# The order of the prologue of a graph-attention kernel: P turned ahead of Q, and where the edge sort and the bias columns stand

## The chip, the cores and the metric

The kernel runs on one core of a Trainium2 chip. The metric is the device time of one execution in microseconds. Its engines are TensorE (PE in the profile; PEld is its weight loads), VectorE (DVE), ScalarE (ACT), GpSimd (POOL) and SyncE (SP), which here only issues transfers.

## The reference, cut to what matters

```python
def _L0_gnn_ref(x, adj, alpha, w, d, fc_w, fc_b):
    x0 = x
    h = einsum('bnd,ed->bne', x, fc_w) + fc_b
    alph = sigmoid(alpha)[:, None]
    w_eff = w * clip(d, 0, 1) @ w.T
    for _ in range(8):                       # dt = 1/8
        f = alph * 0.5 * (adj @ h - h) + h @ w_eff - h + x0
        h = h + dt * f
    return h

def _L1_gnn_ref(H, W_lin, W_val, a, W_out, A0, src, dst):
    Xq, Xv = heads(H @ W_lin.T), heads(H @ W_val.T)          # 4 heads of 32
    e = einsum('behd,hd->beh', leaky_relu(Xq[:, src] + Xq[:, dst], 0.2), a)
    e = e + log(A0[src, dst] + 1e-8)
    attn = softmax of e over the edges of each src
    return (sum over edges of attn * Xv[:, dst], per src) @ W_out.T

x = layernorm(x + _L0_gnn_ref(x, adj, ...))
x = layernorm(x + _L1_gnn_ref(x, ..., adj, src, dst))
```

x is 16 x 512 x 128 in float32, adj 512 x 512, and there are 256 edges.

## The kernel before

One step of the first layer is h -> P h + h Q + dt x with P = (1 - dt) I + dt/2 alph (adj - I) and Q = dt w_eff. Since P works from the left and Q from the right, the eight steps are a polynomial: a sum over k = 0 to 8 of P^k x R_k, and a bias part with P^k applied to ones. It is taken in "baby" steps (P x, P^2 x) and "giant" steps (P^3), so the kernel needs P transposed, P squared and P cubed (p1, p2, p3, each split into a high fp32r part h and a low part l), Q up to its eighth power (qp) and R_k made of them. A product of two split matrices takes three fp32r passes: high-high, high-low, low-high (passes).

The batch of 16 is worked in four passes of four (c = 0 to 3, b = 0 to 3 within one). Everything is ordered by hand: each engine has one written queue, and semaphores tie the queues together. Pass 0 (head) also holds the prologue, which is what the change touches:

- SyncE loads w, fc_w, the four row tiles of adj (into pn), x of the first four batches, the edge lists and the weights.
- VectorE (L1056 to L1071) scales the first two tiles of pn by half_c and adds the diagonal to all four (diagonal, L1053); ScalarE scales the third and fourth (L506, L510). Each finished tile is turned by TensorE into the psum tile yps (turn_p, L711). VectorE also clips d and copies w transposed (wt) and w times d (wtd).
- TensorE makes Q from wtd and wt (L717), Q^2 (L721), Q^3 and Q^4 (L725), Q^5 to Q^8 (L855); ScalarE copies each out into qp (L508, L512, L590, L593), and the next product waits for that copy (q_product, q_copied).
- P's own high and low halves as left factors are pnh and pnl (they lie in y2h and y2l): GpSimd splits tiles 0 and 1 (L432, L434), ScalarE and VectorE tiles 2 and 3 (L588, L1328). P transposed comes out of yps as p1h (ScalarE, L517) and p1l (VectorE, L1075).
- VectorE splits x of batch 0 into xh and xl (L1318, L1320), GpSimd the later ones (split_x, L385, L387).
- baby(c, b, j) is the left product for batch b with p1 (j = 1) or p2 (j = 2), 12 products (L767); its output is copied out as kth and ktl (L527, L1187). power(2) and power(3) are the squaring and cubing, 48 products each into yps (L699).
- rank_edges (L1081 to L1094) ranks the edges by source on VectorE and writes 0/1 matrices: perm (edge to place) and rep (rows of src and dst values). Once all of the left products of batches 0 and 1 are through, TensorE sorts with them: two columns per tile (att <- small,tv), then the nine bias columns qp[i] @ b (L889), then the rows (att <- tv, 128 x 256). edge_index (L1100 to L1113) copies these out, c_cols (the bias columns times binomials) among them.
- make_r (L1154, L1160) forms R_k on VectorE; rights(c, b, p) multiplies kth and ktl by it into yps.
- ScalarE loads a function table three times: for Exp at the start, for Ln in pass 0 (L647), and for Exp ahead of the first softmax, in pass 1 (L568).

Float32 operands that are not marked fp32r make each product two matmul records; fp32r ones make one. Records of both kinds are written f32 in the rows.

Of the kernel before, what the change touches and what calls it, by code (L numbers as in the profile page):

```python
# [35 lines left out]
P = 128  # L36
# [9 lines left out]
def graph_kernel(nc, x, adj, alpha, w, d, fc_w, fc_b, W_lin, W_val, a, W_out, src, dst, out):  # L46
# [22 lines left out]
    with ctx:  # L69
# [72 lines left out]
        perm = edge_ops[:, N:N + ET * E].rearrange("p (t r) -> p t r", t=ET)  # L142
        rows_f = edge_ops[:, 2 * N:2 * N + 2 * E]
        rep = edge_ops[:, 3 * N:3 * N + 2 * ET * P].rearrange("p (s t q) -> p s t q", s=2, t=ET)
        heads = rep.rearrange("q s t e -> q (s t) e")

# [58 lines left out]
        pn_hi_pool = sem("pn_hi_pool")  # L205
# [154 lines left out]
        def _(pool):  # L360
# [65 lines left out]
            def body(c, attend):  # L426
                head = not attend
                if head:

                    for t in range(PAIRS):  # L430
                        pool.wait_ge(pn_ready, t + 1)
                        pool.tensor_copy(pnh[:, t, :], pn[:, t, :]).then_inc(pn_hi_pool, 1)  # L432
                        pool.wait_ge(pn_hi_pool, t + 1)
                        pool.tensor_tensor(pnl[:, t, :], pn[:, t, :], pnh[:, t, :].bitcast(F32), ALU.subtract).then_inc(pn_lo, 1)  # L434

                    pool.wait_ge(x_lo, 1)
# [56 lines left out]
        def _(act):  # L493
# [199 lines left out]
        def _(pe):  # L693
# [829 lines left out]
```

## Time and profile before

| | us |
|---|---|
| three timed runs | 426.17, 422.43, 422.94 (median 422.94) |
| the profiled execution | 421.42 |
| its span, first to last instruction | 419.6 |
| TensorE busy | 388.0 (92%) |
| VectorE, ScalarE, GpSimd busy | 255.8, 145.0, 121.0 |
| mean granted clock of TensorE | 0.978 of full |

The busy times are sums over the whole span and say nothing on who waits for whom; the chain that ended last does. Within the first pass the granted clock is full but for one stretch around 55 us.

### The profile page before, as it was taken

The page shows a single profiled execution, that of the slowest core. Times are in us where ns is not written, and L with a number is a line of the kernel's source. Part 1 is how long each engine was busy: PE and PEld are TensorE (multiplying, and loading weights), DVE is VectorE, ACT ScalarE, POOL GpSimd, SP SyncE. Part 2 cuts the span into 40 slices and gives each one's busy share as a digit, 9 for nine tenths or more (in the row PEclk, how much of TensorE's full clock was granted, in tenths as well). Part 3 has the DMA queues.
Part 4 walks back from the last instruction along what each step waited for, and adds up shares of the span by engine and source line. Part 5 has one row for each costly group of instructions (what it writes and reads, how often), then busy time and mean ns, then how long its engine had stood idle before and what let it go on. Part 6 is the DMA issues. An engine that isn't in the chain of part 4 may idle for free.

```text
span 419.6 us, 5448 instructions
## 1 busy us (share of the span) xinstructions
PE 388.0 (92%) x1968; PEld 333.0 (79%) x1968; DVE 255.8 (61%) x727; ACT 145.0 (35%) x312; POOL 121.0 (29%) x159
## 2 busy tenths in 40 slices
PE   3999999999999999979999999999999999988840
PEld 3778898899888998968889989788899888766730
DVE  7958737355585334794675348846734487575863
ACT  3512312221215243322244544223355333054162
POOL 6101030030023500052648100745380002183045
PEclk9999989999999999999999999999999999999985
DMA  8100000300002300601444103434241030106024
GB/s 223 34 2 0 2 0 0 102 1 2 0 0 102 100 2 0 195 7 54 73 125 122 31 27 87 139 80 85 89 126 51 0 107 20 50 5 98 1 75 126
DMA packets 26943, 24.54 MB, mean 58 GB/s; under 512 B 2978, under 2 KB 20260, under 8 KB 26916
## 3 DMA queue, kind: packets, MB, share of 16 engines
q1 hardware_dynamic: 23348, 17.90, 13.7%
q0 software_dynamic: 2752, 6.29, 7.3%
q8 instruction: 15, 0.25, 0.2%
q10 hardware_dynamic: 816, 0.00, 0.1%
q14 instruction: 12, 0.10, 0.1%
HBM read 15.28 MB, written 8.91 MB: 58 GB/s over the span
## 4 chain that ended last, share of the span: by engine, by line
PE 75%; DVE 15%; ACT 4%; POOL 3%; issue 1%; DMA 1%; SPq 0%; DVEq 0%; POOLq 0%; ACTq 0%
PE yps L699 23%; PE left L767 21%; PE left L789 15%; PE att L699 7%; DVE tv L1229 3%; PE att L755 2%; POOL rstd L399 2%; ACT r L534 1%; PE att L796 1%; PE yps L1008 1%; DVE smg L1296 1%; DVE tv L1223 1%; DVE y L1204 1%; DMA r<-in_adj_dram 1%; DVE y2l L1195 1%
## 5 line engine op out<-in xcount | busy, mean ns | idle before, releaser
L699 PE MATMUL yps<-rh,kth 128*128 128x384 f32 x192 | 65.8, 343 | 0.0
L699 PE MATMUL yps<-rl,kth 128*128 128x384 f32 x192 | 64.6, 337 | 0.0
L699 PE MATMUL yps<-rh,ktl 128*128 128x384 f32 x192 | 64.6, 336 | 0.0
L1195 DVE TENSOR_TENSOR y2l<-yps,y2h 128x256 fp32r<-128x256 f32 x32 | 13.5, 423 | 52.0 <-ACT y L550 51.8
L1187 DVE TENSOR_TENSOR ktl<-left,kth 128x512 fp32r<-128x512 f32 x32 | 22.1, 689 | 36.6 <-ACT kth L527 36.6
L385 POOL CAST xh<-xraw 128x512 fp32r<-128x512 f32 x15 | 9.8, 652 | 112.7 <-DMA xraw<-in_x_dram 90.4
L549 ACT ACTIVATE y2h<-yps 128x256 fp32r<-128x256 f32 x32 | 12.3, 384 | 73.4 <-PE yps L699 73.2
L699 PEld LDWEIGHTS yps<-rh,kth 128*128 128x128 f32 x192 | 36.4, 190 | 0.7 <-issue 0.2
L699 PEld LDWEIGHTS yps<-rl,kth 128*128 128x128 f32 x192 | 36.4, 189 | 0.5
L699 PEld LDWEIGHTS yps<-rh,ktl 128*128 128x128 f32 x192 | 36.3, 189 | 0.0
L527 ACT ACTIVATE kth<-left 128x512 fp32r<-128x512 f32 x32 | 19.0, 594 | 40.0 <-PE left L767 40.0
L399 POOL TENSOR_TENSOR rstd<-moment,nhalf 128x8 f32<-128x8 f32 (+1 forms) x20 | 28.6, 1431 | 2.5 <-POOL moment L397 0.8
L396 POOL TENSOR_TENSOR moment<-moment,eps 128x8 f32<-128x8 f32 (+1 forms) x20 | 4.8, 242 | 79.5 <-DVE moment L1262 75.6
L534 ACT ACTIVATE y<-y,shift,rstd 128x128 f32<-128x128 f32 x44 | 17.8, 483 | 26.9 <-POOL shift L401 26.9
L789 PE MATMUL left<-sh,p3h 128*128 128x512 f32 x64 | 25.6, 400 | 0.4
L767 PE MATMUL left<-p1h,xh 128*128 128x512 f32 x64 | 25.7, 402 | 0.2 <-DVE p1l L1075 0.2
L789 PE MATMUL left<-y2h,p3h 128*128 128x512 f32 x64 | 25.6, 400 | 0.2
L767 PE MATMUL left<-p2h,xh 128*128 128x512 f32 x64 | 25.7, 401 | 0.0
L767 PE MATMUL left<-p1h,xl 128*128 128x512 f32 x64 | 25.1, 393 | 0.0
L767 PE MATMUL left<-p1l,xh 128*128 128x512 f32 x64 | 25.0, 391 | 0.0
L767 PE MATMUL left<-p2h,xl 128*128 128x512 f32 x64 | 25.0, 391 | 0.0
L789 PE MATMUL left<-sl,p3h 128*128 128x512 f32 x64 | 25.0, 391 | 0.0
(297 smaller groups left out, 937.7 us busy)
## 6 DMA issues: line engine op xcount, KB each, us to landing
xraw<-in_x_dram SPq DMA_DIRECT2D x16, 256.0 KB, 4.0
x_rows<-y SPq DMA_DIRECT2D x12, 256.0 KB, 2.2
r<-x_rows SPq DMA_DIRECT2D x3, 1024.0 KB, 8.2
out_dram<-r SPq DMA_DIRECT2D x12, 256.0 KB, 2.3
u_rows_d<-tv SPq DMA_DIRECT2D x6, 256.0 KB, 2.1
r<-in_adj_dram SPq DMA_DIRECT2D x4, 256.0 KB, 3.9
out_dram<-xraw SPq DMA_DIRECT2D x4, 256.0 KB, 2.3
r<-u_rows_d,small POOLq DMA_INDIRECT x12, 5.5
```

Source lines behind the costliest of these rows:

```text
L385: pool.tensor_copy(xh[:, b % 2, :, :], xraw[:, :, b * D:(b + 1) * D]).then_inc(x_hi, 1)
L399: pool.tensor_tensor(rstd[:, k, ts, :], var, nhalf[:, 0:n, :], ALU.pow).then_inc(ln_rstd[k], n)
L527: act.activation(kth[:, b % 2, j, :], left[(j - 1) % 2][:, :], ACT.Copy).then_inc(left_hi, 1)
L534: ins = act.activation(tiles[:, t, cols], (tiles[:, t, cols] if bank is None else bank[:, cols]), ACT.Identity, bias=shift[:, k, t, b:b + ...
L549: act.activation(y2h[:, 2 * p:2 * p + 2, b * D:(b + 1) * D], ps[:, :, 2 * D:3 * D], ACT.Copy)
L699: mm = pe.matmul(out_ap, l, r, start=(i == 0), stop=(i == len(todo) - 1))
L755: mm = pe.transpose(xt_bank(b)[:, t * P:(t + 1) * P], xraw[:, t, b * D:(b + 1) * D], ident[:, :])
L767: mm = pe.matmul(ps[:, :], l, r, start=(m == 0 and i == 0), stop=(m == NT - 1 and i == 2))
L789: mm = pe.matmul(ps[:, :], l, r, start=(m == 0 and i == 0), stop=(m == NT - 1 and i == 2))
L1187: dve.tensor_tensor(ktl[:, b % 2, j, :], left[(j - 1) % 2][:, :], kth[:, b % 2, j, :].bitcast(F32), ALU.subtract).then_inc(left_free, 1)
L1195: dve.tensor_tensor(y2l[:, rows, cols], ps[:, :, 2 * D:3 * D], y2h[:, rows, cols].bitcast(F32), ALU.subtract)
L1229: ins = dve.tensor_tensor_scan(vv[:, b, :], same[:, :], vv[:, b, :], 0.0, ALU.mult, ALU.add)
```

## The change

Five edits, all in the prologue and pass 0:

1. TensorE turns all four tiles of P first and makes Q only then; VectorE accordingly does both of its tiles of pn before it touches d and w. Q^2 stands behind the first baby product, Q^3 and Q^4 behind the first tile of P squared, Q^5 to Q^8 behind the second. ScalarE's copies of them move along, and the copy of f (into r_k(8)) stands behind P's low halves on VectorE.
2. GpSimd waits for x's low half of batch 0 ahead of its two tiles of pnh and pnl, instead of behind them; its low halves have a semaphore of their own (pn_lo_pool), and the first tile of P squared waits for each k apart, where the squaring waited for all four.
3. perm and rep are written as fp32r into gh and gl (perm_r, rep_r), and the row sort uses them so; the two-column sort still reads perm as float32.
4. The nine bias columns are made in att[1] between the second and third tile of P cubed; VectorE copies them out in a function c_columns behind make_r, and the second transposition of x waits for that (c_copied), behind batch 1's first baby product.
5. ScalarE takes one element's Exp right behind the Ln in pass 0, and the table load of pass 1 is no longer there.

```diff
@@ names
-        perm = edge_ops[:, N:N + ET * E].rearrange("p (t r) -> p t r", t=ET)
+        perm_r = gh[:, 0, :].rearrange("p (t r) -> p t r", t=ET)
+        rep_r = gl[:, 0, :].rearrange("p (s t q) -> p s t q", s=2, t=ET)
@@ GpSimd, body
+                    pool.wait_ge(x_lo, 1)
                     for t in range(PAIRS):
...
-                        pool.tensor_tensor(pnl[:, t, :], pn[:, t, :], pnh[:, t, :].bitcast(F32), ALU.subtract).then_inc(pn_lo, 1)
-
-                    pool.wait_ge(x_lo, 1)
+                        pool.tensor_tensor(pnl[:, t, :], pn[:, t, :], pnh[:, t, :].bitcast(F32), ALU.subtract).then_inc(pn_lo_pool, 1)
@@ ScalarE
-            act.wait_ge(adj_loaded[2], 16)
-            act.activation(pn[:, 2, :], pn[:, 2, :], ACT.Copy, scale=half_c[:, 2:3]).then_inc(pn_scaled, 1)
-            act.wait_ge(q_product, 1)
-            act.activation(qp[:, 1, :], att[1][:, 2 * D:3 * D], ACT.Copy, scale=DT).then_inc(q_copied, 1)
-            act.wait_ge(adj_loaded[3], 16)
-            act.activation(pn[:, 3, :], pn[:, 3, :], ACT.Copy, scale=half_c[:, 3:4]).then_inc(pn_scaled, 1)
-            act.wait_ge(q_product, 2)
-            act.activation(qp[:, 2, :], att[1][:, 3 * D:4 * D], ACT.Copy).then_inc(q_copied, 1)
+            for t in range(PAIRS, NT):
+                act.wait_ge(adj_loaded[t], 16)
+                act.activation(pn[:, t, :], pn[:, t, :], ACT.Copy, scale=half_c[:, t:t + 1]).then_inc(pn_scaled, 1)
...
                     power_hi(0, p1h)
+                    act.wait_ge(q_product, 1)
+                    act.activation(qp[:, 1, :], att[1][:, 2 * D:3 * D], ACT.Copy, scale=DT).then_inc(q_copied, 1)
                     for t in range(PAIRS, NT):
                         act.wait_ge(pn_ready, t + 1)
                         act.activation(pnh[:, t, :], pn[:, t, :], ACT.Copy).then_inc(pn_hi, 1)
+                    act.wait_ge(q_product, 2)
+                    act.activation(qp[:, 2, :], att[1][:, 3 * D:4 * D], ACT.Copy).then_inc(q_copied, 1)
...
                     act.activation(log_c, a_edge, ACT.Ln, bias=log_eps).then_inc(logs, 1)
+                    act.activation(small[:, 94:95], ones[:, 0:1], ACT.Exp)
@@ TensorE
-            turn_p(0)
+            for n in range(NT):
+                turn_p(n)
             pe.wait_ge(wt_ready, 1)
             pe.matmul(att[1][:, 2 * D:3 * D], wtd, wt, start=True, stop=True).then_inc(q_product, 1)
-            turn_p(1)
-            turn_p(2)
-            pe.wait_ge(q_copied, 1)
-            pe.matmul(att[1][:, 3 * D:4 * D], qp[:, 1, :], qp[:, 1, :], start=True, stop=True).then_inc(q_product, 1)
-            turn_p(3)
-            pe.wait_ge(q_copied, 2)
-            pe.wait_ge(f_copied, 1)
-            pe.matmul(att[0][:, 0:2 * D], qp[:, 2, :], flat(qp[:, 1:3, :]), start=True, stop=True).then_inc(q_product, 1)
@@ TensorE, body, behind baby(c, 0, 1, p1h, p1l, 0)
+                    pe.wait_ge(q_copied, 1)
+                    pe.matmul(att[1][:, 3 * D:4 * D], qp[:, 1, :], qp[:, 1, :], start=True, stop=True).then_inc(q_product, 1)
+                    power(2, p1h, p1l, range(1), True)
+                    pe.wait_ge(q_copied, 2)
+                    pe.wait_ge(f_copied, 1)
+                    pe.matmul(att[0][:, 0:2 * D], qp[:, 2, :], flat(qp[:, 1:3, :]), start=True, stop=True).then_inc(q_product, 1)
+                    power(2, p1h, p1l, range(1, 2))
...
-                    pe.wait_ge(pn_lo, NT)
-                    power(2, p1h, p1l)
+                    power(2, p1h, p1l, range(2, NT))
...
-                    power(3, p2h, p2l)
+                    power(3, p2h, p2l, range(2))
                     pe.wait_ge(m_copied, 1)
+                    pe.wait_ge(bias_loaded, 16)
+                    for i in range(K):
+                        mm = pe.matmul(att[1][:, i:i + 1], qp[:, i, :], b_c, start=True, stop=True)
+                    mm.then_inc(c_product, 1)
+                    power(3, p2h, p2l, range(2, NT))
                     turn_x(c, 0)
-                    turn_x(c, 1)
...
                 baby(c, 1, 1, p1h, p1l)
+                if head:
+                    pe.wait_ge(c_copied, 1)
+                    turn_x(c, 1)
...
-                        mm = accumulate(att[1][:, s * E:(s + 1) * E], [(rep[:, s, t, :], perm[:, t, :]) for t in range(ET)])
+                        mm = accumulate(att[1][:, s * E:(s + 1) * E], [(rep_r[:, s, t, :], perm_r[:, t, :]) for t in range(ET)])
@@ VectorE, new
+            def c_columns():
+                dve.wait_ge(c_product, 1)
+                for k in range(K):
+                    col = STEPS - k
+                    for i in (ROW(k // BABY) + k % BABY, ROW(k // BABY) + BABY + k % BABY)[0:1 if k < BABY else 2]:
+                        ins = dve.tensor_scalar(c_cols[:, i:i + 1], att[1][:, col:col + 1], float(comb(STEPS, k)), None, ALU.mult)
+                link(ins)
+                dve.sem_inc(c_copied, 1)
```

TensorE's order in the prologue before, from the transposition of w and fc_w to the first baby product (r is pn, y holds w, Q and R; att, left and yps are psum):

```order
L706 MATMUL att<-ident,y 128x128 x2
L711 MATMUL yps<-ident,r 128x128 x4
L717 MATMUL att<-y 128x128
L711 MATMUL yps<-ident,r 128x128 x8
L721 MATMUL att<-y 128x128
L711 MATMUL yps<-ident,r 128x128 x4
L725 MATMUL att<-y 128x256
L767 MATMUL left<-p1h,xh 128x512
```

The same place in the changed kernel:

```order
L708 MATMUL att<-ident,y 128x128 x2
L713 MATMUL yps<-ident,r 128x128 x16
L720 MATMUL att<-y 128x128
L769 MATMUL left<-p1h,xh 128x512
L769 MATMUL left<-p1l,xh 128x512
```

Two of the three products of Q's powers have left this stretch, and Q itself stands behind all sixteen transposes. VectorE's order in the same place, before, from the first scaled tile of pn to P's low halves:

```order
L1058 TENSOR_SCALAR r<-r,small 128x512
L1053 SCALAR_TENSOR_TENSOR r<-ident,small,r 128x128
L1064 TENSOR_SCALAR small<-small 128x1
L1066 COPY y<-att 128x128
L1067 TENSOR_SCALAR y<-y,small 128x128
L1058 TENSOR_SCALAR r<-r,small 128x512
L1053 SCALAR_TENSOR_TENSOR r<-ident,small,r 128x128 x3
L1071 COPY y<-att 128x128
L1318 CAST xh<-xraw 128x512
```

And in the changed kernel:

```order
L1069 TENSOR_SCALAR r<-r,small 128x512
L1064 SCALAR_TENSOR_TENSOR r<-ident,small,r 128x128
L1069 TENSOR_SCALAR r<-r,small 128x512
L1064 SCALAR_TENSOR_TENSOR r<-ident,small,r 128x128
L1074 TENSOR_SCALAR small<-small 128x1
L1076 COPY y<-att 128x128
L1077 TENSOR_SCALAR y<-y,small 128x128
L1064 SCALAR_TENSOR_TENSOR r<-ident,small,r 128x128 x2
L1333 CAST xh<-xraw 128x512
```

The second tile has moved ahead of d and w, and the copy of f is gone from here. TensorE's order where the edges are sorted, before, from the last product of batch 1 to the first right-hand product:

```order
L767 MATMUL left<-p2h,xl 128x512
L881 MATMUL att<-ident,y 128x128 x3
L699 MATMUL att<-small,tv 128x2 x4
L889 MATMUL att<-small,y 128x1 x9
L699 MATMUL att<-tv 128x256 x4
L699 MATMUL yps<-rh,kth 128x384
```

And in the changed kernel:

```order
L769 MATMUL left<-p2h,xl 128x512
L896 MATMUL att<-ident,y 128x128 x3
L701 MATMUL att<-small,gh 128x2 x4
L701 MATMUL att<-gh,gl 128x256 x4
L701 MATMUL yps<-rh,kth 128x384
```

The nine one-column products (eighteen pieces on the chip) are gone from here, and the row sort reads gh and gl.

## Rows read from the trace of the kernel before

**Rows 1.** The page, the chain that ended last by engine.

```profile
PE 75%; DVE 15%; ACT 4%; POOL 3%; issue 1%; DMA 1%; SPq 0%; DVEq 0%; POOLq 0%; ACTq 0%
```

**Rows 2.** The chain that ended last in order of time, 0 to 175 us: start, us, what.

```profile
12.64 3.00 PE left L767 x12
...
28.27 0.86 PE att L860 x2
...
49.11 0.33 PE att L881 x3
49.44 0.79 PE att L699 x8
50.23 2.01 PE att L889 x18
...
172.73 0.42 ACT smf L568
```

**Rows 3.** The diagonals' line: times in ns, min/median/max.

```profile
L1053 DVE SCALAR_TENSOR_TENSOR r<-ident,small,r x4: 340/523/1237, 5.7 to 8.7; 128x128 f32<-128x128 f32 x4
```

**Rows 4.** VectorE in order of time, 7 to 11 us: start, us, engine, line, operation.

```profile
7.23 2.12 DVE L1053 SCALAR_TENSOR_TENSOR r<-ident,small,r 128x128 f32<-128x128 f32 x3
...
9.47 1.36 DVE L1318 CAST xh<-xraw 128x512 fp32r<-128x512 f32 x1
```

**Rows 5.** GpSimd in order of time, 6 to 11 us.

```profile
6.81 1.51 POOL L434 TENSOR_TENSOR y2l<-r,y2h 128x512 fp32r<-128x512 f32 x1
8.54 0.67 POOL L432 CAST y2h<-r 128x512 fp32r<-128x512 f32 x1 [0.22 <-DVE r L1053]
9.29 1.27 POOL L434 TENSOR_TENSOR y2l<-r,y2h 128x512 fp32r<-128x512 f32 x1
```

**Rows 6.** ScalarE in order of time, at 6.7, 89 and 170 us.

```profile
6.70 0.72 ACT L506 ACTIVATE r<-r,small 128x512 f32<-128x512 f32 x1 [3.28 <-DMA r<-in_adj_dram]
...
89.18 0.39 ACT L549 ACTIVATE y2h<-yps 128x256 fp32r<-128x256 f32 x1 [3.92 <-PE yps L699]
...
169.75 1.28 ACT L568 ACT_TABLE_LOAD   x1
```

**Rows 7.** TensorE in order of time, 8 to 16 us.

```profile
8.53 1.97 PE L711 MATMUL yps<-ident,r 128*128 128x128 f32 x8 [0.88 <-DVE r L1053]
...
10.71 1.06 PE L711 MATMUL yps<-ident,r 128*128 128x128 f32 x4
...
15.48 1.02 PE L855 MATMUL att<-y 128*128 128x512 f32 x2
```

**Rows 8.** VectorE in order of time, 16 to 24 us.

```profile
16.31 0.69 DVE L1187 TENSOR_TENSOR ktl<-left,kth 128x512 fp32r<-128x512 f32 x1 [0.33 <-ACT kth L527]
...
23.85 0.17 DVE L1168 TENSOR_TENSOR avh<-u,avh 128x4 fp32r<-128x4 f32 x1
```

**Rows 9.** VectorE in order of time, softmax of pass 1 and of pass 2.

```profile
178.37 1.48 DVE L1298 TENSOR_TENSOR sme<-smf,smg 128x256 f32<-128x256 f32 x1
...
260.83 0.42 DVE L1298 TENSOR_TENSOR sme<-smf,smg 128x256 f32<-128x256 f32 x1
```

**Rows 10.** TensorE in order of time, 52 to 55 us.

```profile
52.10 2.83 PE L699 MATMUL att<-tv 128*128 128x256 f32 x8
54.36 0.88 PE L699 MATMUL yps<-rh,kth 128*128 128x384 f32 x1
```

**Rows 11.** TensorE in order of time, in the tail.

```profile
392.75 0.28 PE L699 MATMUL yps<-attn_l,headrow 128*128 128x256 f32 x1
...
393.46 0.28 PE L699 MATMUL yps<-attn_l,headrow 128*128 128x256 f32 x1
```

**Rows 12.** Two stretches: us, TensorE busy (instructions), granted clock, DMA share, GB/s.

```profile
53.06:56.48 3.42, 3.42 (x11) 0.50 0.00 0
54.36:57.00 2.64, 2.64 (x11) 0.60 0.00 0
```

**Rows 13.** The transposes' line from 8.70 to 12.10: busy, weight loads, clock, DMA.

```profile
8.70:12.10 3.40, 2.85 (x12) 2.26 (x12) 1.00 1.00 219
```

More of the change, by code:

```diff
@@ L713, in turn_p, with power @@
                         mm.then_inc(pow_ready, 1)
-            turn_p(0)
+            for n in range(NT):
+                turn_p(n)
             pe.wait_ge(wt_ready, 1)
             pe.matmul(att[1][:, 2 * D:3 * D], wtd, wt, start=True, stop=True).then_inc(q_product, 1)
-            turn_p(1)
-            turn_p(2)
-            pe.wait_ge(q_copied, 1)
-            pe.matmul(att[1][:, 3 * D:4 * D], qp[:, 1, :], qp[:, 1, :], start=True, stop=True).then_inc(q_product, 1)
-            turn_p(3)
-            pe.wait_ge(q_copied, 2)
-            pe.wait_ge(f_copied, 1)
-            pe.matmul(att[0][:, 0:2 * D], qp[:, 2, :], flat(qp[:, 1:3, :]), start=True, stop=True).then_inc(q_product, 1)
-            def power(n, ph, pl, tiles=range(NT)):
+            def power(n, ph, pl, tiles=range(NT), first=False):
                 pe.wait_ge(pow_lo, NT * (n - 1))
@@ L731, in power @@
                     cols = slice(t * P, (t + 1) * P)
-                    accumulate(yps[:, t, :], [q for k in range(NT) for q in passes(
-                        pnh[:, k, cols], pnl[:, k, cols], ph[:, k, :], pl[:, k, :])]).then_inc(pow_ready, 1)
+                    for k in range(NT):
+                        if first and t == 0:
+                            if k < PAIRS:
+                                pe.wait_ge(pn_lo_pool, k + 1)
+                            else:
+                                pe.wait_ge(pn_lo, k - PAIRS + 1)
+                        for i, (l, r) in enumerate(passes(pnh[:, k, cols], pnl[:, k, cols], ph[:, k, :], pl[:, k, :])):
+                            mm = pe.matmul(yps[:, t, :], l, r, start=(k == 0 and i == 0), stop=(k == NT - 1 and i == 2))
+                    mm.then_inc(pow_ready, 1)
             def u_step(s, ph, pl):
@@ L882, in body @@
                     pe.wait_ge(keys_ranked, 1)
-                    pe.wait_ge(bias_loaded, 16)
                     for r in range(ET):
-                        accumulate(att[0][:, 3 * D + 2 * r:3 * D + 2 * r + 2],
-                                   [(perm[:, t, r * P:(r + 1) * P], cols_f[:, t::2]) for t in range(ET)])
-                    for i in range(K):
-                        col = 3 * D + 2 * ET + i
-                        mm = pe.matmul(att[0][:, col:col + 1], qp[:, i, :], b_c, start=True, stop=True)
+                        mm = accumulate(att[0][:, 3 * D + 2 * r:3 * D + 2 * r + 2],
+                                        [(perm_r[:, t, r * P:(r + 1) * P].bitcast(F32), cols_f[:, t::2]) for t in range(ET)])
                     mm.then_inc(w_turned, 1)
@@ L1061, in _ @@
                 diagonal(t)
[L1062 to L1067 removed]
+            dve.wait_ge(gnn_loaded, 48)
+            link(dve.tensor_scalar(d_c, d_c, 0.0, 1.0, ALU.max, ALU.min))
+            dve.wait_ge(w_turned, 1)
+            link(dve.tensor_copy(wt, att[0][:, 0:D]))
+            dve.tensor_scalar(wtd, wt, d_c, None, ALU.mult).then_inc(wt_ready, 1)
             for t in range(PAIRS, NT):
@@ L1101, in edge_index @@
                                   wh[:, :, :].rearrange("p i e -> p (i e)").bitcast(F32), ALU.subtract)
-                for k in range(K):
-                    col = 3 * D + 2 * ET + STEPS - k
-                    for i in (ROW(k // BABY) + k % BABY, ROW(k // BABY) + BABY + k % BABY)[0:1 if k < BABY else 2]:
-                        dve.tensor_scalar(c_cols[:, i:i + 1], att[0][:, col:col + 1], float(comb(STEPS, k)), None, ALU.mult)
                 link(dve.tensor_copy(sorted_c, att[0][:, 3 * D:3 * D + 2 * ET].rearrange("p (t s) -> p t s", t=ET)))
@@ L1321, in body @@
                     power_lo(0, p1h, p1l)
+                    for t in range(PAIRS, NT):
+                        dve.wait_ge(pn_hi, t - PAIRS + 1)
+                        dve.tensor_tensor(pnl[:, t, :], pn[:, t, :], pnh[:, t, :].bitcast(F32), ALU.subtract).then_inc(pn_lo, 1)
+                    dve.tensor_copy(r_k(STEPS), att[0][:, D:2 * D]).then_inc(f_copied, 1)
                     dve.tensor_copy(qp[:, 0, :], ident[:, :])
@@ L1325, in body @@
                     dve.tensor_copy(ident_r[:, :], ident[:, :])
-                    for t in range(PAIRS, NT):
-                        dve.wait_ge(pn_hi, t - PAIRS + 1)
-                        dve.tensor_tensor(pnl[:, t, :], pn[:, t, :], pnh[:, t, :].bitcast(F32), ALU.subtract).then_inc(pn_lo, 1)
                     baby_lo(c, 0, 1)
@@ L1333, in body @@
                     link(ins)
-                    dve.wait_ge(pn_lo, NT)
+                    dve.wait_ge(pn_lo, PAIRS)
+                    dve.wait_ge(pn_lo_pool, PAIRS)
                     dve.memset(urows, 0.0)
@@ L1340, in body @@
                     make_r()
+                    c_columns()
                     power_lo(2, p3h, p3l)
```

14 lines of the change are left out of this document (4 added, 10 removed).

## The prediction

> **What bounds the kernel now.** I read the page first: TensorE makes up 75% of the chain that ended last [rows 1]. Then the chain in order of time, which shows where: from the first baby product at 12.64 us TensorE's own work makes up the whole chain of the first pass, with the matrix squarings, the bias columns and the sort of the edge rows in it [rows 2]. Up to 12.64 the chain runs through VectorE, which turns adj into P, and TensorE, which transposes it. In passes 1 to 3 the chain leaves TensorE for the softmax, but that stretch starts at TensorE's transposes and moves with it. So I count what the change takes off or puts on TensorE's line up to about 57 us, and look at each moved job only for whether it comes late.
>
> **Prologue: P ahead of Q.** VectorE's four diagonals took 0.34 us at the least and 1.24 at the most [rows 3]. The long one is the second: it starts at 7.23 and GpSimd's subtraction of the first low half runs from 6.81 to 8.32 [rows 4, 5]; the cast of x at 9.47 (1.36 us) lies beside GpSimd's second subtraction, 9.29 to 10.56, in the same way. The change lets GpSimd start only once x's low half is done, so both stalls go. The same seven VectorE operations then end at 7.23 + 0.35 = 7.6 instead of 8.5, and the other two diagonals follow at 7.95 and, when ScalarE has scaled the fourth tile (0.72 us behind the third, which it starts at 6.70 [rows 6]), at about 8.5. TensorE's transposes, 0.23 us apart there (8 in 1.97 [rows 7]), are then bound by themselves: the third tile from 8.0, the fourth from 8.9. Before, the fourth started at 10.71 and the first baby product 1.93 later. VectorE in that time casts x without the stall (0.5 at most, an estimate: its last 0.28 lay behind GpSimd's end at 10.56) and subtracts (0.69 by the same size [rows 8]), to 9.7, before it is wanted for P's low half. So the product starts at 8.9 + 1.93 = 10.9, 1.75 earlier.
>
> Not all of it stays. By their durations these early operations run at the 1.2 GHz level, though the profile shows 1.00 for the clock there: the same fp32 transposes are 0.23 apart at 8.5 us and three take 0.33 in all at 49 us [rows 2]. By 12.64 the engine has risen, as 12 products then take 2.84 to the next job at 15.48 [rows 7]. If the rise comes at the same time as before, the 1.75 us won are worked at half rate, and 0.87 stays; if it comes with the earlier start, all of it. I take **-1.2** (bounds -0.9 and -1.75; a later rise is a rival).
>
> **Q's powers go behind the first product.** They were done while TensorE waited for P's low half; now they stand on its line at full clock. The second power is two pieces of 128 columns, 0.22 by the 0.11 of a transposed tile; the next two powers are two pieces of 256 columns, half of the 0.86 that two pieces of 512 take [rows 2], 0.43. **+0.65**, in full, since no wait of TensorE stands there in which they could be done; it would be less (down to 0) only if TensorE waited there for a low half anyway.
>
> **GpSimd late with two low halves.** It starts at 9.7 and needs 2.0 to 2.2 for a cast and a subtraction (8.54 to 10.56 [rows 5]), so the second is there at 13.8 to 14.1. TensorE wants it 0.22 + 0.68 us after the first baby product ends, at 14.9 if that ends at about 14. VectorE's own two (third and fourth) may wait their turn behind GpSimd, as its subtraction in the softmax took 1.48 beside GpSimd and 0.42 alone [rows 9]; they then end at 14.4 and 15.7 and are wanted at 15.6 and 16.3. **0**, bounds 0 and +0.6.
>
> **Edge ranks and P squared's low half.** ScalarE takes the first baby product out only after Q's third and fourth powers, so VectorE starts on it 3 us later relative to TensorE: with E the end of that product, at E + 4.5. From there to the staged columns it took 16.31 to 24.02, 7.7 us [rows 8]. The first low tile of P squared is then ready at E + 12.8, and the product that reads it stands at E + 0.22 + 10.9 + 0.43 + 0.86 + 1.7 = E + 14.1 (10.9 are 48 products 0.227 apart, 1.7 and 0.86 the two-piece products of 512 columns [rows 2]). Cover of 1.3 us, **0**; each us of delay past it costs a us.
>
> **Bias columns.** The 18 pieces take 2.01 us of the chain before [rows 2] and as much in the middle of P cubed: **0** for moving. They wait for VectorE's copies out of the same bank, which need 3 to 4 us after the second baby product, and two tiles of P cubed (5.4 us) stand ahead of them. VectorE writes the columns after the R blocks, about 3 us before TensorE asks for them with the second transposition of x. Its low halves of P cubed come 1 us later; they are next read by the first right-hand product, 4 us on.
>
> **Sort in fp32r.** The product by the 0/1 rows took 8 pieces, from 52.10 to the start of the first right-hand product at 54.36: 2.26 us [rows 10]. In fp32r it is four instructions of 256 columns; that shape runs 0.118 apart in the tail (six steps from 392.75 to 393.46 [rows 11]). 4 x 0.118 = 0.47. **-1.8** (at 1.2 GHz 0.9 would be left: -1.4).
>
> **The clock behind it.** From 49.2 to 52.1 the engine had only products of one or two columns [rows 2], and the granted clock fell inside the sort; from 54.36 to 57.00 it was 0.60 in the mean, so 2.64 x 0.40 = 1.06 us were lost [rows 12]. After the change the thin stretch there is 0.33 of transposes and 0.8 of two-column products; the other 2.0 us are twelve away. I take the fall as gone: **-1.05**, with 0 as the other bound, since an ordinary execution of before need not have it.
>
> **The exponential's table.** Load number two of pass 0 moves from 169.75, where it lasted 1.28 and ended at 171.03, while the exponential waited for VectorE until 172.73 [rows 2, 6]. It was hidden. In pass 0 the next job of ScalarE came after 3.92 us of idleness [rows 6], which covers a load of 1.28 and a one-element operation. **0** on both sides. The copy of diagonal work, of f, and of the identity on VectorE changes places only among jobs with slack.
>
> **Sum.** -1.2 + 0.65 - 1.8 - 1.05 = **-3.4 us**. From the profiled execution's 421.42 (span 419.6) that gives 418.0. That execution lies 1.5 below the median of the three timed runs, 422.94; the same difference from there is **419.5 us**, 0.8% less. I forecast that number. One per cent, 4.2 us, is about what a measurement of this kernel can tell from no change, as the three runs spread over 3.7 us.
>
> **Rivals.**
>
> A. The clock falls amid P cubed instead. For it: 2.0 us of one-column products did stand in the stretch after which it fell before [rows 2], and now they are in one piece between dense work. Against it: before, they had 0.8 us of two-column products and three transposes at their side. A fall there lasts about as long as the one before, from 53.06 to 56.48 at 0.50 [rows 12], and costs half of 3.4: +1.7, so 421.2. Chance 0.18.
>
> B. The clock rises later in the prologue. With all four tiles turned first, TensorE does nothing but transposes up to the product of W at 10 us, and stands still for half a us before the baby product. The only climb that the trace shows whole ran from the first dense piece at 52.10 [rows 10] to 56.5, 4.4 us. From 10.9 that is 15.3: 4.4 us at half rate, and the product ends at 10.9 + 4.4 + (2.84 - 2.2) = 15.9 where it ended at 15.48. The first term is then +0.45 instead of -1.2: 421.1. Against it: in the 3.4 us from 8.70 to 12.10 TensorE had 2.85 of transposes [rows 13] and was fast at 12.64. Chance 0.1.
>
> The Trainium skill (TensorE: Matmul & The Clock Gate, PE-mode transpose) says that transposes don't count as activity for the clock gate in the same way; by that rule this would be the usual outcome, but the trace of before disagrees, since the clock had risen after 2.85 us of them in 3.40.
>
> C. Slower than before: the first squaring is worked at 1.2 GHz. Same place, but without a climb while TensorE's dense work is cut by waits for low halves from GpSimd and VectorE. Each us at half rate costs 0.5, so the saving of 3.4 us is used up when the low level lasts 6.8 us longer than I take it, to about 19 us. At 21 us it would be 424. The waits are at most 0.6 us by the row work above, which speaks against it. Chance 0.05.
>
> D. The change doesn't reach the chain in full, or it does and luck adds. In the softmax of pass 1 GpSimd's split of x fell on VectorE's product (1.48 against 0.42 [rows 9]), which cost about 1.4 us of chain; it may fall otherwise, as in pass 2, where nothing stood beside it: 418.1. Chance 0.1. The reverse, that ordinary runs lacked the slow clock at 53 to 56 us and only -2.35 remains, gives 420.6 and belongs to the forecast's spread.
>
> **Numbers.** Forecast 0.57 (418.3 to 420.8), A 0.18, B 0.10, C 0.05, D 0.10. The range goes from 417.1 (D with the whole of the first term) to 422.3 (A or B with the upper bounds of the waits), and leaves out C and some of both ends. Faster by over 1% means under 418.7: D and a fifth to a third of the forecast, 0.28. Slower by over 1% means over 427.2: only the far end of C, 0.04. The same 0.68.
>
> **What the changed profile would show.** Second diagonal near 0.35 us and no stalled cast; first baby product at 10.9; no idle TensorE before the first squaring's second block; 18 one-column pieces at about 37 us; four pieces for the sort at 0.12 each; the right-hand products at full clock; two table loads side by side at 83 us less the gain, none in pass 1; and TensorE's pieces from 60 us on all 3.4 us earlier. Wrong would be a clock below 1 between 37 and 45 us, products 0.43 apart after 13 us, or a wait ahead of the second baby product.

## The result, and the profile after

Four runs of each kernel on one chip: 417.87 us (417.47 to 418.69) against 422.69 (421.89 to 426.17), ratio 0.9885, 95% interval 0.9847 to 0.9924. That is 1.6 us below the forecast of 419.5 and inside its range; it is just over the 1% that the forecast put at 0.28. A later repetition (10 runs against 21, below) gave 419.38 us, ratio 0.9945 [0.9919, 0.9972]. So the change is worth 2.3 to 4.8 us, and the two results meet only at 0.992. The profiled execution took 417.55 us, 3.87 less than the one before; its span is 415.8 (before 419.6), its mean granted clock 0.982.

The chain that ended last in the changed kernel, in order of time: start, us, what. An x12 counts TensorE's records, called pieces below. It answers to [rows 2].

```profile
6.17 3.26 PE yps L713 x13
...
10.09 0.70 DVE p1l L1084
...
10.93 3.38 PE left L769 x12
14.30 0.22 PE att L857 x2
...
17.30 0.43 PE att L861 x2
...
28.56 2.77 PE left L769 x12
...
36.77 1.90 PE att L876 x18
...
50.65 0.33 PE att L896 x3
50.97 1.37 PE att L701 x12
52.34 6.24 PE yps L701 x36
58.59 2.77 PE left L769 x12
```

The first baby product starts at 10.93 (forecast 10.9, before 12.64). Q's powers stand on TensorE's line (0.22 and 0.43). The bias columns lie in P cubed at 36.77, and the piece behind the sort's products begins at 58.59, where the same piece before began at 61.94: 3.35 earlier, against a sum of 3.4.

The diagonals' line and VectorE in order of time (start, us, engine, line, operation), as in [rows 3, 4]:

```profile
L1064 DVE SCALAR_TENSOR_TENSOR r<-ident,small,r x4: 351/352/352, 5.8 to 8.3; 128x128 f32<-128x128 f32 x4
```

```profile
8.59 0.42 DVE L1333 CAST xh<-xraw 128x512 fp32r<-128x512 f32 x1
...
12.49 1.76 DVE L1339 TENSOR_TENSOR y2l<-r,y2h 128x512 fp32r<-128x512 f32 x1
```

GpSimd, which stood beside them in [rows 5]:

```profile
9.80 0.61 POOL L435 CAST y2h<-r 128x512 fp32r<-128x512 f32 x1 [6.39 <-DVE xl L1335]
...
12.41 1.29 POOL L437 TENSOR_TENSOR y2l<-r,y2h 128x512 fp32r<-128x512 f32 x1
```

All four diagonals take 0.35 and the cast of x 0.42, where 1.24 and 1.36 stood. The stall has moved to VectorE's third low half of P (1.76 beside GpSimd's 12.41), where TensorE doesn't wait for it.

TensorE at the first baby product and at the sort, for [rows 7, 10]; the bracket is the idle time before:

```profile
9.86 0.64 PE L720 MATMUL att<-y 128*128 128x128 f32 x2
10.93 0.76 PE L769 MATMUL left<-p1h,xh 128*128 128x512 f32 x1 [0.44 <-DVE p1l L1084]
11.49 0.52 PE L769 MATMUL left<-p1l,xh 128*128 128x512 f32 x1
11.85 0.39 PE L769 MATMUL left<-p1h,xl 128*128 128x512 f32 x1
...
51.62 0.72 PE L701 MATMUL att<-gh,gl 128*128 128x256 f32 x4
52.18 0.34 PE L701 MATMUL yps<-rh,kth 128*128 128x384 f32 x1
```

The sort is 0.56 from its start to the next product. The first two baby pieces are 0.56 and 0.36 apart and the later ones 0.23: the clock rose inside the first 0.9 us. The clock over the stretch of [rows 12]:

```profile
49.00:57.00 8.00, 8.00 (x51) 1.00 0.01 2
```

ScalarE, for [rows 6]: two table loads side by side, and then still 2.40 us of idleness.

```profile
80.32 1.28 ACT L648 ACT_TABLE_LOAD   x1
...
81.93 1.28 ACT L649 ACT_TABLE_LOAD   x1
...
85.83 0.39 ACT L546 ACTIVATE y2h<-yps 128x256 fp32r<-128x256 f32 x1 [2.40 <-PE yps L701]
```

The softmax of pass 1, for [rows 9]. GpSimd's cast of the next x starts at 174.51. Before, all three products of VectorE there were stretched beside GpSimd (0.82, 1.48 and 0.71); now the first takes 0.42 and only the other two are long:

```profile
174.62 0.83 DVE L1313 TENSOR_TENSOR sme<-smf,smg 128x256 f32<-128x256 f32 x1
175.48 1.37 DVE L1314 TENSOR_TENSOR attn_l<-sme,attn_h 128x256 fp32r<-128x256 f32 x1
```

### The profile page after: what moved, and what is told of

It is laid out like the page before. It is cut to its first block, busy times and chain, and to the rows that moved or that the text cites. A ratio compares the mean times of both kernels' runs of the same rounds, so it can differ in the third digit from the quotient of the medians.

```text
span 415.8 us, 5443 instructions
## 1 busy us (share of the span) xinstructions
PE 385.1 (93%) x1964; PEld 330.4 (79%) x1964; DVE 256.3 (62%) x727; ACT 144.9 (35%) x313; POOL 121.6 (29%) x159
## 4 chain that ended last, share of the span: by engine, by line
PE 75%; DVE 15%; ACT 4%; POOL 3%; issue 1%; DMA 1%; SPq 0%; DVEq 0%; POOLq 0%; ACTq 0%
PE left L769 21%; PE yps L701 18%; PE left L791 15%; PE att L701 6%; PE yps L734 5%; DVE tv L1244 3%; PE att L757 2%; POOL rstd L401 2%; ACT r L531 2%; PE att L798 1%; PE yps L1019 1%; DVE smg L1311 1%; DVE tv L1238 1%; DVE y L1219 1%; DMA r<-in_adj_dram 1%
## 5 line engine op out<-in xcount | busy, mean ns | idle before, releaser
L769 PE MATMUL left<-p1h,xh 128*128 128x512 f32 x64 | 26.1, 407 | 0.4 <-DVE p1l L1084 0.4
L769 PE MATMUL left<-p2h,xh 128*128 128x512 f32 x64 | 25.8, 403 | 0.0
L769 PE MATMUL left<-p1l,xh 128*128 128x512 f32 x64 | 25.2, 393 | 0.0
L769 PE MATMUL left<-p1h,xl 128*128 128x512 f32 x64 | 25.1, 393 | 0.0
L769 PE MATMUL left<-p2h,xl 128*128 128x512 f32 x64 | 25.0, 391 | 0.0
L791 PE MATMUL left<-sh,p3l 128*128 128x512 f32 x64 | 25.0, 390 | 0.0
```

Source lines behind the costliest of these rows:

```text
L769: mm = pe.matmul(ps[:, :], l, r, start=(m == 0 and i == 0), stop=(m == NT - 1 and i == 2))
L791: mm = pe.matmul(ps[:, :], l, r, start=(m == 0 and i == 0), stop=(m == NT - 1 and i == 2))
```

## The experiments

All were timed in five rounds, in three groups; each group has its own runs of the kernel before (421.77, 421.97 and 421.90 us). I compare ratios to those. The ratios have intervals of about 0.3% (1.3 us) to either side, so durations inside the traces decide what is smaller.

| kernel | median us (lowest to highest, runs) | ratio, interval |
|---|---|---|
| before again | 422.08 (419.98 to 424.02, 12) | 0.9995 [0.9966, 1.0023] |
| change again | 419.38 (417.51 to 421.90, 10) | 0.9945 [0.9919, 0.9972] |
| sort in fp32 | 420.57 (418.82 to 425.00, 12) | 0.9985 [0.9950, 1.0020] |
| bias columns at the sort | 420.51 (417.66 to 424.60, 12) | 0.9971 [0.9934, 1.0008] |
| GpSimd first | 420.77 (419.37 to 425.24, 12) | 0.9992 [0.9958, 1.0026] |
| table load in pass 1 | 418.81 (417.24 to 422.96, 12) | 0.9930 [0.9896, 0.9964] |
| prologue alone | 423.24 (419.34 to 424.58, 12) | 1.0011 [0.9981, 1.0040] |
| sort alone on before | 419.90 (418.15 to 423.78, 12) | 0.9951 [0.9920, 0.9981] |
| splits behind | 415.78 (414.97 to 417.18, 5) | 0.9858 [0.9826, 0.9890] |
| splits behind both | 416.00 (414.54 to 417.13, 5) | 0.9853 [0.9820, 0.9887] |
| added products | 419.33 (417.81 to 422.10, 11) | 0.9936 [0.9903, 0.9970] |
| added products, splits behind both | 414.62 (413.99 to 415.36, 6) | 0.9805 [0.9769, 0.9841] |

### Both kernels again

The changed kernel and the kernel before, unaltered.

> The changed kernel once more, unaltered, for a firmer ratio than four executions give. My sum says 0.992 of before, the first measurement said 0.9885. If only the terms of pass 0 count, the ratio lies at 0.990 to 0.993; if the slow stretches of the clock in ordinary executions of before count more than in its profiled one, below 0.989.

> The kernel before, unaltered. It gives a second trace of it, for two questions. First: does its first baby product always run at the 2.4 GHz level (3.0 us for 12 pieces from 12.6 on), where the changed order took 4.8 to 5.05 us in three of eight traces? If half clock there comes from starting 1.7 us earlier (rival B of the prediction), this trace shows 3.0 and a start at 12.6; if it comes from chance alone, 4.8 to 5 us can stand here too. Second: does the granted clock fall between 49 and 56 us again (the sort and the first right-hand products 2.3 and 6.9 us long)? The ratio should be 1.00 within 0.4%.

The ratio of the change is 0.9945, above the 0.990 to 0.993 that was expected, though its interval reaches down to 0.9919; that of the kernel before is 0.9995.

The chain of the kernel before, second trace, at the sort and the products behind it:

```profile
12.61 3.17 PE left L767 x12
...
52.43 1.83 PE att L699 x8
54.27 6.24 PE yps L699 x36
```

The fp32 sort takes 1.83 here and the products behind it 6.24; the chain of the first trace has 2.69 and 7.01 for them. So the fall of the clock at the sort isn't in every execution. From the two-column products to the end of these products the first trace took 12.50 us, this one 10.87: that fall cost 1.63.

### The sort in fp32

```diff
-        perm_r = gh[:, 0, :].rearrange("p (t r) -> p t r", t=ET)
-        rep_r = gl[:, 0, :].rearrange("p (s t q) -> p s t q", s=2, t=ET)
+        perm = edge_ops[:, N:N + ET * E].rearrange("p (t r) -> p t r", t=ET)
...
-                        mm = accumulate(att[1][:, s * E:(s + 1) * E], [(rep_r[:, s, t, :], perm_r[:, t, :]) for t in range(ET)])
+                        mm = accumulate(att[1][:, s * E:(s + 1) * E], [(rep[:, s, t, :], perm[:, t, :]) for t in range(ET)])
```

> The changed kernel with the edge sort back in float32 (perm and rep in tv as before), all else as changed. My theory (the sort's own pieces): 8 pieces of 256 columns at 0.213 against 4 at 0.118, so TensorE's line behind it is 1.2 us later than in the changed kernel, with the clock still full; time about 1.2 us above it. Rival (the clock alone): the stretch of sort and thin products is what makes the clock fall, so it falls again and 2.3 us come back. Rival (the sort was hidden): under 0.3 us.

TensorE at the first baby product, then the chain at the sort:

```profile
10.97 0.77 PE L768 MATMUL left<-p1h,xh 128*128 128x512 f32 x1 [0.44 <-DVE p1l L1083]
11.53 0.63 PE L768 MATMUL left<-p1l,xh 128*128 128x512 f32 x1
...
15.63 0.39 PE L768 MATMUL left<-p1h,xl 128*128 128x512 f32 x1
```

```profile
52.70 2.62 PE att L700 x16
55.32 6.25 PE yps L700 x36
```

2.62 against 1.37 for the two sorts together: fp32r is worth 1.25 us at full clock, as expected (1.2). The clock stays up behind the fp32 sort too (6.25), so what keeps it up is not fp32r. And here rival B stands in a trace: the baby pieces are 0.43 apart for 4.4 us, and this product takes 5.05 us in all.

### The bias columns back at the sort

```diff
@@ TensorE, behind power(3, p2h, p2l, range(2))
-                    for i in range(K):
-                        mm = pe.matmul(att[1][:, i:i + 1], qp[:, i, :], b_c, start=True, stop=True)
@@ TensorE, between the two-column sort and the row sort
+                    for i in range(K):
+                        col = 3 * D + 2 * ET + i
+                        mm = pe.matmul(att[0][:, col:col + 1], qp[:, i, :], b_c, start=True, stop=True)
...
```

VectorE's copies of the columns go back behind the sort too.

> The changed kernel with the nine bias columns back between the two-column sort and the row sort, and their copies back in the edge index. My theory: the 18 pieces cost their 2.0 us in either place, but thin products then stand for 3.1 us in a row and the granted clock falls behind them, which costs 1.0 to 1.7 us (the right-hand products 0.32 apart for some us). Rival (the place doesn't matter): clock stays full, within 0.3 us of the changed kernel. Rival (the copies of the columns on VectorE delay the row copy and GpSimd's fetch): TensorE waits, visible as idle time before the third transposition of x.

```profile
49.03 0.79 PE att L701 x8
49.82 2.50 PE att L899 x18
52.32 1.06 PE att L701 x4
53.38 8.41 PE yps L701 x36
```

The chain shows the columns at 2.50, the fp32r sort at 1.06 in place of 0.58, and the products behind it at 8.41 in place of 6.24. The clock fell although the sort is short. At full clock the four rows would take 0.79, 2.01, 0.58 and 6.24, so this fall cost 3.14 us, twice the one in the first trace of before and more than the 1.0 to 1.7 expected. By the timed runs the columns' old place costs 0.26% (1.1 us) against the repeated change, with intervals that overlap.

### The sort in fp32r alone, on the kernel before

```diff
-        perm = edge_ops[:, N:N + ET * E].rearrange("p (t r) -> p t r", t=ET)
+        perm_r = gh[:, 0, :].rearrange("p (t r) -> p t r", t=ET)
+        rep_r = gl[:, 0, :].rearrange("p (s t q) -> p s t q", s=2, t=ET)
...
-                        mm = accumulate(att[1][:, s * E:(s + 1) * E], [(rep[:, s, t, :], perm[:, t, :]) for t in range(ET)])
+                        mm = accumulate(att[1][:, s * E:(s + 1) * E], [(rep_r[:, s, t, :], perm_r[:, t, :]) for t in range(ET)])
...
```

> The kernel before with one edit: the sort of the edge rows runs in fp32r (one piece of 256 columns in place of two fp32 pieces), 16 products in all. Theory: the sort falls from 2.26 to about 0.5 us wherever the clock was full (-1.8 us), and the first right-hand products behind it take 6.2 us in place of 6.9 where the clock stays up (a further -0.7 to -1.0). So 420.0 for the median, -1.8 at the least and -2.7 at the most; the prologue stays as before (second diagonal at 1.2 us, first baby product at about 12.6, taking 2.9). Rival: the granted clock falls there in any case, as in the run with the late bias columns, and the products behind it take 7 us or more: no gain over -1.0.

```profile
50.29 2.01 PE att L890 x18
52.30 0.58 PE att L700 x4
52.88 6.24 PE yps L700 x36
```

0.58 against 1.83 in the second trace of before: again 1.25, not the 1.8 expected, which came from a sort in a partly slow clock. The ratio says 2.1 us (0.49%), with an interval from 0.8 to 3.4. The clock did not fall in this trace, though the columns stand at the sort. Over all traces with the columns there (before twice, prologue alone, columns back, this one) it fell in three of five; over the nine with the columns in P cubed, in none. If the place made no difference, the three falls would all lie among these five once in 36 times. Moving the columns is therefore what the clock term rests on.

### The new prologue alone

The changed prologue, with fp32 sort, bias columns at the sort and the table load in pass 1.

> The changed kernel with the sort in float32, the bias columns late and no extra Exp: only the prologue's order and GpSimd's wait are left of the change. My theory: first baby product 1.6 to 1.8 us earlier than before for the same landing of adj, Q's powers take 0.65 of it back, and behind the thin products the clock falls as before: net gain 0.3 to 1.1 us, that is 0.1 to 0.3%. Rival (the prologue carries most of the change): 2 us or more.

```profile
11.09 4.82 PE left L767 x12
...
51.35 2.62 PE att L897 x18
53.97 3.62 PE att L699 x8
57.59 7.13 PE yps L699 x36
```

No gain in 12 runs (ratio 1.0011) where 0.3 to 1.1 us was expected; the interval leaves room for 0.8 us at most. The first baby product is early (11.09), but at half clock (4.82), and the clock fell at the sort again: the last three rows and the two-column products ahead of them (0.79) take 14.16 us, where 2.01, 1.83, 6.24 and 0.79 would be 10.87. This fall cost 3.3 us.

### GpSimd first

```diff
@@ GpSimd
-                    pool.wait_ge(x_lo, 1)
                     for t in range(PAIRS):
...
+                    pool.wait_ge(x_lo, 1)
```

> The changed kernel with GpSimd's two tiles of P's halves ahead of its wait for x, as before. My theory: GpSimd and VectorE keep each other off, so one diagonal takes over 1 us and the cast of x over 1 us again; the first baby product comes 1.0 to 1.7 us later than 10.9 and, since the clock is low there in part, the total is 0.5 to 1.5 us more. Rival (the order on TensorE alone gives the gain): the first product stays within 0.3 us of 10.9.

VectorE and GpSimd in order of time:

```profile
7.05 1.24 DVE L1064 SCALAR_TENSOR_TENSOR r<-ident,small,r 128x128 f32<-128x128 f32 x1
...
8.96 1.62 DVE L1064 SCALAR_TENSOR_TENSOR r<-ident,small,r 128x128 f32<-128x128 f32 x2
```

```profile
6.82 1.32 POOL L436 TENSOR_TENSOR y2l<-r,y2h 128x512 fp32r<-128x512 f32 x1
```

The stall is back at its old length, 1.24, and the first baby product starts at 12.61. So TensorE's new order wins nothing without GpSimd's wait; the early start is GpSimd's. Its second baby product starts at 29.86, later than the 29.12 to 29.29 of before, since Q's powers now stand ahead of it. Against the repeated change the ratio is 0.47% (2.0 us) higher, with overlapping intervals, for 1.7 us of later start. The Trainium skill (SBUF — State Buffer, Who interferes with whom) says that a VectorE instruction with two SBUF inputs and a GpSimd instruction that reads SBUF contend for a shared port pair, and that whichever comes second is blocked until the first is done. The rows agree in the main: the diagonal that started inside the subtraction (6.82 to 8.14) ended at 8.29. That is 0.15 us behind the subtraction, less than the 0.35 that a diagonal takes alone, so not all of its time was blocked, or GpSimd's end is recorded late.

### The table load in pass 1

```diff
-                    act.activation(small[:, 94:95], ones[:, 0:1], ACT.Exp)
```

> The changed kernel without the extra Exp in pass 0, so the table load stands in pass 1 again. My theory: the load is hidden there, 0 within 0.2 us, and the exponential of pass 1 starts at the same distance behind VectorE's subtraction. Rival: the load delays the exponential, up to 1.3 us more.

ScalarE in pass 1:

```profile
165.83 1.28 ACT L565 ACT_TABLE_LOAD   x1
168.81 0.42 ACT L565 ACTIVATE smf<-smg 128x256 f32<-128x256 f32 x1 [1.70 <-DVE smg L1302]
```

Ratio 0.9930, no worse than the change again. The exponential waits another 1.70 us behind the load for VectorE. The load was hidden, as forecast.

### GpSimd's splits of the next x behind the attention values

The profile after showed GpSimd on VectorE's softmax products; this order takes it away.

```diff
@@ GpSimd, body
-                if c + 1 < CHUNKS:
-                    pool.wait_ge(x_loaded, 16 * NT * (c + 2))
-                    split_x(c + 1, 0)
-                    split_x(c + 1, 1)
                 if attend:
                     for p in range(2):
...
+                if c + 1 < CHUNKS:
+                    pool.wait_ge(x_loaded, 16 * NT * (c + 2))
+                    split_x(c + 1, 0)
+                    split_x(c + 1, 1)
```

> The changed kernel with GpSimd's splits of the next pass's x behind its low halves of the attention values, in passes 1 and 2. My theory: in pass 1 the splits fall on VectorE's softmax (1.2 to 1.8 us lost there, TensorE idle for 1.9 us and more, and the clock can fall behind that); with them moved TensorE's longest wait there is about 0.5 us as in pass 2, and the time is 1.3 to 3 us under the changed kernel. Rival (the collision only moves to VectorE's splits of y, and those release TensorE): within 0.5 us of it. On the other side: x comes too late for the next pass, TensorE waits at 204 us.

VectorE in the softmax of pass 1, then TensorE's longest wait between 150 and 200 us (us in total, times, longest):

```profile
174.66 0.41 DVE L1313 TENSOR_TENSOR sme<-smf,smg 128x256 f32<-128x256 f32 x1
175.11 0.42 DVE L1314 TENSOR_TENSOR attn_l<-sme,attn_h 128x256 fp32r<-128x256 f32 x1
```

```profile
PE att L701 <- issue: 0.5, 1, 0.5
```

Both products are at 0.4, and TensorE waits 0.5 where it waited 1.9 in the trace of after. Pass 1 (from one `left L769 x48` entry on the chain to the next) is 81.06 us in place of 82.42, pass 2 81.09 in place of 81.79. Over the eight traces of the changed order with GpSimd's old order, the two passes together took 164.2 to 167.7 us, 165.5 in the mean (for the repeated change by TensorE's own rows), against 162.2 here: 3.3 less, where the timed runs say 3.6 (419.38 against 415.78). Up to 3 was expected. The profiled execution itself is only 0.8 us shorter than that of after, as its part behind pass 2 took 130.9 us in place of 129.6, with the clock at 0.70 from 380 us on in place of 0.82. In the next kernel both low halves also wait for the second high half (`pool.wait_ge(av_hi, 2 * c)`):

> As the run before, and GpSimd's first low half of the attention values also waits for the second one's high half, so that it doesn't stand beside VectorE's scans (2.32 for two where 1.27 is the free time). My theory: VectorE gets 1.05 us back per pass, but TensorE has work there until its idle end of 0.1 to 0.3 us, so 0 to 1 us less than the run before in all. Rival: the low halves come too late for TensorE's product with them and cost up to 1.3 us per pass.

Its passes are 80.66 and 80.74 us, its ratio the same within the interval; its first baby product ran at half clock (5.00).

In the traces in which TensorE waited 1.9 to 2.9 us there, the granted clock then fell between 175 and 189 us in five of eleven (columns back, GpSimd first, table load in pass 1, before again, added products), and pass 1 took 83.7 to 84.4 us in those; in none of the three with 0.5, which is too few to tell from chance. (Of the six others five took 82.4 to 83.0; the repeated change, which waited 2.9 us, took 83.4, and had such a fall in pass 2, 266 to 280 us, which took 84.3.) The runs scatter less too, over 2.6 us at most in place of 4.0 to 6.9, though there are only five or six of them.

### Added products in the prologue

```diff
+            def warm(n):
+                for i in range(n):
+                    pe.matmul(left[1][:, :], staged[:, 0, 0:P], staged[:, 0:2, :], start=True, stop=True)
+            warm(9)
...
             for n in range(NT):
                 turn_p(n)
+                warm((1, 2, 0, 0)[n])
...
+            warm(5)
```

> The changed kernel with 17 added products on TensorE that nothing reads (fp32r, 512 columns each, of the zeros that VectorE first writes to the staging tile, into the second half of the left accumulators): 9 ahead of the transposition of w, 1 and 2 behind the first and second tile of P, 5 behind Q. They fill time in which TensorE waits for VectorE's diagonals and for P's low half. Theory: the half clock in the prologue comes from an engine that has done little before the first baby product. Then this product runs at full rate from its first piece in every execution: 2.8 us from about 10.7, where the changed kernel took 3.4 in one trace and 4.8 to 5.05 in three of eight. That is -0.6 to -2.2 us by the execution, -1.2 for the median, 416.7. Rivals: the added products hold back P's transposes and P's low half by their own length (up to +0.8 us, 418.7); or the clock is set by something else and nothing moves (417.9).

> The products of e12_warm together with the order of GpSimd in e10_split_av_behind (its splits of the next x behind the low halves of the attention values). e10 gave 416.0 with a first baby product that ran at half clock in its trace. Theory: both gains add up, 416.0 - 1.2 = 414.8, with passes of 80.7 us and a first baby product of 2.8 us; at best 414. Rival: the prologue's clock is not what the added products change; then 416.0 again.

The chain of the second of the two:

```profile
10.07 1.17 PE left L707 x5
11.23 2.78 PE left L777 x12
```

2.78 and 2.79 in the two traces, the fastest first baby products of all. In the first of the two the piece behind the sort's products starts at 57.81, in the second at 58.28, where the changed order with this sort has 58.05 to 60.22 by the trace. The times of the first don't show a gain: 419.33 where 416.7 was expected, and 0.9936 against the repeated change's 0.9945. With intervals of 0.3% a gain of 1 us can't be told there. With GpSimd's splits behind, 414.62 us (expected 414.8), ratio 0.9805, is the best of all, 7.3 us under before; against the same order without the added products it is 0.5% (2 us) less, with intervals that still overlap slightly.

## Why the prediction came out as it did

**Sum.** Forecast -3.4; in the two profiled executions -3.35 at the end of pass 0, then -0.4 in the softmax of pass 1 and nothing after it. By repeated runs it is 2.3. The places of the gain were right. That the sum agrees so closely is in part luck: the sort was priced too high, the fall of the clock too low, and a half clock in the first baby product, which the sum left out, did not occur in the profiled execution.

**Prologue, -1.2.** GpSimd's order gives the early start (10.93 as forecast, and 12.61 without it). The first product of Q^5 to Q^8 at 15.48 answers to Q^2 at 14.14: -1.34. The weak step is the chance of rival B, 0.10. The first baby product took:

- in the order of before, three traces (twice before, once with the sort alone): 3.00, 3.17, 3.12 us
- changed prologue, seven traces with it on the chain: 3.38, 5.05, 2.98, 2.97, 4.82, 3.00, 5.00; an eighth had its pieces 0.23 apart
- started late again by GpSimd first: 3.00
- with added products: 2.79, 2.78

At half clock in three of eight, the whole early start is lost and 0.1 to 0.4 us more, much as rival B worked it out: the next job starts at 15.75 to 15.86, where in the order of before it was 15.48 to 15.62. The prediction's own sign of being wrong, products 0.43 apart after 13 us, stands in these three traces. The second baby product then starts at 30.2 us instead of 28.0 to 28.6, where before it was 29.12 to 29.29. Its mean over the eight, 29.1 with the eighth at about 28.2, is only 0.1 us better than the 29.2 before. That agrees with the prologue alone, which measured no gain. What sets the clock there is not settled: adj landed early and late in both kinds, and the same sixteen transposes stand ahead. That TensorE did more beforehand and then had no slow piece fits, on two traces.

By the sentence of the Trainium skill (TensorE: Matmul & The Clock Gate, PE-mode transpose) that the prediction names, half clock would be the rule here. The traces don't bear it out as one. The trace of before, which the prediction set against it, is weak evidence, as Q's powers stood between the transposes there. The repeated change is clear: its transposes are done in 3.60 us where after took 3.89, the last ones 0.11 apart in place of 0.21, and TensorE had done nothing but transposes by then.

```profile
6.17 3.60 PE L713 MATMUL yps<-ident,r 128*128 128x128 f32 x16 [1.28 <-DVE r L1064]
9.60 0.39 PE L720 MATMUL att<-y 128*128 128x128 f32 x2
```

In four more of the eight only the product that makes Q stood between the transposes and the baby product, and the clock was up within the first 0.9 us of the latter.

**Q's powers, +0.65.** The gain from 1.34 at 14.14 shrinks to 0.56 at the second baby product (28.56 against 29.12): +0.78. The two powers stand on the chain at the forecast 0.22 and 0.43; the other 0.12 is the squaring, 11.03 us in three parts where it took 10.91 in one.

**GpSimd late, edge ranks, bias columns: 0.** TensorE's chain runs from 10.93 to 61.8 without a wait. Eighteen pieces in P cubed took 1.90, before 2.01; VectorE's stall beside GpSimd (1.76) stayed hidden.

**Sort, -1.8, and clock, -1.05.** Together 2.85; measured in the pair of profiles (12.50 - 2.01 - 7.62) 2.87. The split was wrong: the 2.26 us of [rows 10] (2.69 on the chain) lay in part in a slow clock. At full clock the chain has 1.83 and then 0.58, -1.25, where the forecast had -1.8. The fall itself cost 1.63 in the first trace of before, where the forecast had 1.05, and 3.14 and 3.3 in the two other traces that show one. It happened in three of five traces, so a mean over the five is 1.6. By the traces it goes with the bias columns: behind the fp32 sort without them the clock stayed up.

**Table, 0.** Right; the run without it shows no loss.

**Rival A** (fall amid P cubed) stands in no trace. **Rival C** needed a low clock until 19 us; the longest lasted to about 15.4. **Rival D** came true for 0.4 us: GpSimd's cast fell on VectorE in another way, 1.9 us of waiting in place of 2.3. The rest of the wait, 1.4 us, went only with a new order of GpSimd's own queue.

**Average by its parts:** an estimate from the traces is -0.1 (prologue and powers), -1.25 and -1.6, together -3.0 us. The two measurements of the change, 4.8 (3.2 to 6.5) and 2.3 (1.2 to 3.4), lie on either side of it; the interval of the first just misses it. The clock's share rests on five traces with costs of 0, 0, 1.6, 3.1 and 3.3 us, and is the least certain.

## What to carry to other kernels

A gain that starts work earlier on TensorE counts only if the clock is up by then; the same kernel shows both levels at the same place in different executions, so take several traces before a clock term goes into a sum (the five here gave 0 to 3.3 us at one place), and read a short operation's price from a trace in which the products behind it run at full rate. When VectorE's float32 operations vary by a factor of two to four, look for GpSimd in the same microseconds and move GpSimd's work, not VectorE's. And the largest gain here (3.6 us) lay not in the stretch that was changed, but in the order of GpSimd's queue in passes 1 and 2, chiefly in one wait of about 2 us, behind which the clock also fell in five of eleven traces.

## What the runs showed of the hardware

- The granted clock in the profile reads 1.00 where pieces of 512 columns are 0.43 apart (11 to 15 us of the run with the fp32 sort). Only the spacing shows the level there.
- Eighteen one-column pieces cost 1.90 to 2.01 us at full clock and up to 2.62 beside a fall: 0.106 to 0.112 apiece for one column, against 0.145 for an fp32r piece of 256 columns in the sort (0.58 for four).
- ScalarE loads a table while the operation that needs it still waits for its data: 165.83 to 167.11, with the exponential at 168.81.
- A float32 transposition of 128x128 leaves one record (sixteen for the four tiles of P, at L713), where a float32 product of the same size leaves two (Q, at L720).
